# A fused four-layer kernel: early steps, the head of the expert phase and the joints between its batches in another order

## What was changed

- In the scan, `early_tokens` stands ahead of the sparse products of the same step.
- In the head, TensorE gets 8 products without use before `channels(0)`, 8 before the logits of batch 0, 10 before `channels(1..3)` and 8 after them; `channels(1..3)` move behind `largest_all(0)` and write banks of their own. ACT and DVE split the even half of the first exponentials' quarter 0 early (`first`, `exp_lo_half`), DVE spreads its inverse root over the drains and puts the maxima, `under` and `weights` ahead of part of the other normalising, and `unit_hi`/`unit_lo` of batches 1 to 3 are interleaved with the splits.
- In each batch but the last, `divide` of quarter 3 stands ahead of the drain and maxima of the next batch.
- At each joint, `largest_all` moves ahead of `mix(b, 2)`; ACT's `weigh` and DVE's `under` and `weights` move ahead of `out_(b, 3)`.

```diff
@@ -1319,9 +1319,9 @@
                     terms = (2 * h - 26, 2 * h - 25) if h < 29 else ()
+                taken = early_tokens(t - P)
                 for i in terms:
                     sparse(e, i)
-                taken = early_tokens(t - P)
                 if t < S - 1:
@@ -1607,13 +1607,13 @@
              ("load_w load_b2 half ones seed seed_hi seed_in t stat var sd rstd shifted norm sq sqr l2 unit_t unit_hi unit_lo "
-              "log drained top max topc gt gr all below weight exp exp_hi exp_lo tok_hi tokw rowr rows et etd et_dve et_act "
+              "log drained top max topc gt gr all below weight exp exp_hi exp_lo tok_hi tokw rowr rows first et etd et_dve et_act "
               "slot in_dve in_act den den_out hid div gelu out so_act so_dve mix x3 dve").split()}
...
         STATE_BANK = (2, 3, 6, 7)
-        UNIT_BANK = (4, 5)
+        UNIT_BANK = (5, 2, 3, 7)
 
@@ -1700,10 +1700,8 @@
                 pe.wait_ge(s["norm"], b + 1)
-                if b >= 2:
-                    pe.wait_ge(s["unit_lo"], b - 1)
                 for c in range(KC):
-                    t = pe.transpose(bank[UNIT_BANK[b % 2]][:, c * P:(c + 1) * P], k.normed[:, 2 * b + 1, c * P:(c + 1) * P], k.ident[:, :])
+                    t = pe.transpose(bank[UNIT_BANK[b]][:, c * P:(c + 1) * P], k.normed[:, 2 * b + 1, c * P:(c + 1) * P], k.ident[:, :])
                 t.then_inc(s["unit_t"], 1)
@@ -1735,6 +1733,8 @@
                     pe.wait_ge(s["so_dve"], NQ * b)
+                else:
+                    pe.wait_ge(s["unit_lo"], 2 + j)
                 out = bank[2 + j].bitcast(F16)
@@ -1777,6 +1777,8 @@
                     pe.wait_ge(s["div"], n0)
+                else:
+                    pe.wait_ge(s["unit_lo"], B)
                 if q == 0 and b:
@@ -1893,21 +1895,29 @@
 
+            def keep_warm(times):
+                for _ in range(times):
+                    pe.matmul(bank[1][:, 0:D], k.w_cat[:, 0, 0, 0:P], k.w_cat[:, 0, 1, 0:D], start=True, stop=True)
+
             for b in range(B):
...
                 t.then_inc(s["t"], 1)
+            keep_warm(8)
             channels(0)
+            keep_warm(8)
             for q in range(NQ):
                 logits(0, q)
-            for b in range(1, B):
-                channels(b)
-            pe.wait_ge(s["unit_lo"], B)
             pe.wait_ge(s["half"], 1)
...
             largest_all(0)
+            pe.wait_ge(s["drained"], NQ)
+            keep_warm(10)
+            for b in range(1, B):
+                channels(b)
+            keep_warm(8)
 
@@ -1958,10 +1968,10 @@
                 slots_out(b, 3)
+                if more:
+                    largest_all(b + 1)
                 mix(b, 2)
                 conditioned(router)
-                if more:
-                    largest_all(b + 1)
                 mix(b, 3)
@@ -2043,7 +2053,7 @@
                 act.wait_ge(s["unit_t"], b + 1)
-                act.activation(k.unit_parts[:, 0, :, (2 * b + 1) * P:(2 * b + 2) * P], bank[UNIT_BANK[b % 2]][:, 0:D].rearrange("p (c n) -> p c n", c=KC), ACT.Copy).then_inc(s["unit_hi"], 1)
+                act.activation(k.unit_parts[:, 0, :, (2 * b + 1) * P:(2 * b + 2) * P], bank[UNIT_BANK[b]][:, 0:D].rearrange("p (c n) -> p c n", c=KC), ACT.Copy).then_inc(s["unit_hi"], 1)
 
@@ -2095,12 +2105,18 @@
             exps_even(0)
-            for b in range(1, B):
-                unit_hi(b)
+            for q in range(NQ):
+                act.wait_ge(s["exp"], 1)
+                t = act.activation(expl_parts[:, 0, 0, q * 512:(q + 1) * 512], expl[:, 0, q * 512:(q + 1) * 512], ACT.Copy, scale=ESC)
+                if q == 0:
+                    t.then_inc(s["first"], 1)
             exps_odd(0)
             weigh(0)
+            act.wait_ge(s["exp"], 2)
             for q in range(NQ):
-                exp_hi(0, q)
+                act.activation(expl_parts[:, 0, 1, q * 512:(q + 1) * 512], expl[:, 1, q * 512:(q + 1) * 512], ACT.Copy, scale=ESC).then_inc(s["exp_hi"], 1)
+                if q < B - 1:
+                    unit_hi(q + 1)
             for b in range(1, B):
@@ -2137,10 +2153,11 @@
                     exps_odd(b + 1)
+                if more:
+                    weigh(b + 1)
                 out_(b, 3)
...
                 if more:
-                    weigh(b + 1)
                     for q in range(NQ):
@@ -2159,7 +2176,7 @@
                 tokens = slice((2 * b + 1) * P, (2 * b + 2) * P)
-                dve.tensor_tensor(k.unit_parts[:, 1, :, tokens], bank[UNIT_BANK[b % 2]][:, 0:D].rearrange("p (c n) -> p c n", c=KC),
+                dve.tensor_tensor(k.unit_parts[:, 1, :, tokens], bank[UNIT_BANK[b]][:, 0:D].rearrange("p (c n) -> p c n", c=KC),
                                   k.unit_parts[:, 0, :, tokens], ALU.subtract).then_inc(s["unit_lo"], 1)
@@ -2416,28 +2433,43 @@
             ch.link(dve.tensor_scalar(l2[:, own], tmp[:, own], scale[:, 0:1], 1.0 / MSC, ALU.mult, ALU.mult))
-            for _ in inverse_root(dve, ch, rstd[:, others], var[:, others], tmp[:, others]):
-                pass
+            root = inverse_root(dve, ch, rstd[:, others], var[:, others], tmp[:, others])
+
+            def root_steps(n):
+                for _ in range(n):
+                    next(root)
+
+            def exp_lo_half(j):
+                return dve.scalar_tensor_tensor(expl_parts[:, 1, j, 0:512], expl[:, j, 0:512], ESC, expl_parts[:, 0, j, 0:512], ALU.mult, ALU.subtract)
+
+            root_steps(6)
+            drain(0, 0)
+            root_steps(2)
+            drain(0, 1)
+            root_steps(2)
+            drain(0, 2)
             shifted(1)
-            drain(0, 0)
-            normed(1)
-            shifted(2)
-            drain(0, 1)
-            normed(2)
-            shifted(3)
-            drain(0, 2)
-            normed(3)
+            dve.wait_ge(s["first"], 1)
+            exp_lo_half(0)
             drain(0, 3)
             maxima(0)
-            for b in range(1, B):
-                unit_lo(b)
+            shifted(2)
+            shifted(3)
             largest(0)
+            normed(1)
+            normed(2)
             under(0)
-            exp_lo(0, 0)
+            normed(3)
             dve.wait_ge(s["ones"], 1)
             weights(0)
-            for q in range(1, NQ):
-                exp_lo(0, q)
+            dve.wait_ge(s["exp_hi"], 1)
+            exp_lo_half(1).then_inc(s["exp_lo"], 1)
+            unit_lo(1)
+            exp_lo(0, 1)
+            unit_lo(2)
+            exp_lo(0, 2)
+            unit_lo(3)
+            exp_lo(0, 3)
             row_scales(0)
@@ -2492,21 +2524,21 @@
                 out_(b, 1)
+                divide(b, 3)
                 ahead(3)
...
                     maxima(b + 1)
-                divide(b, 3)
                 out_(b, 2)
...
                     largest(b + 1)
+                    under(b + 1)
+                    weights(b + 1)
                 out_(b, 3)
                 if more:
-                    under(b + 1)
                     exp_lo(b + 1, 0)
-                    weights(b + 1)
                     exp_lo(b + 1, 1)
```

## The computation

```python
# GRU: 256 steps in sequence over 4 states of 256 (the scan runs over S)
h_new = (1 - z) * n + z * h
...
# soft MoE, per batch b: N = 256 tokens, E * S = 16 * 128 = 2048 slots
x_ln = (x - mean) / sqrt(var + LN_EPS) * gamma + beta
x_n = _l2norm(x_ln, -1) * scale
logits = einsum('bnd,des->bnes', x_n, _l2norm(mu, 0))
dispatch = softmax(logits, axis=1)                       # over tokens
combine = softmax(logits.reshape(B, N, E * S), axis=-1)  # over slots
slot_in = einsum('bnd,bnes->besd', x_ln, dispatch)
h = gelu(einsum('besd,edh->besh', slot_in, W1) + b1)
slot_out = einsum('besh,ehd->besd', h, W2) + b2
out = einsum('bsd,bns->bnd', slot_out.reshape(B, E * S, D), combine)
```

## Baseline

| | before |
| --- | --- |
| time, median of 3 (us) | 860.03 |
| time of the profiled execution (us) | 859.81 |
| its span (us) | 858.1 |
| mean granted TensorE clock, share of full | 0.979 |
| TensorE busy, share of the span | 92% |
| VectorE (DVE) busy | 65% |
| ScalarE (ACT) busy | 46% |
| the scan's products (L1224), first to last start | 177.2 to 589.9 |
| the head, from the first state transpose to `slots_in` of batch 0 | 591.00 to 612.16 |
| `slots_in` of quarter 0 of batches 1, 2, 3, starts | 659.58, 703.95, 748.36 |

### Profiler output for the unedited kernel

One profiled execution on the slowest core, in us unless ns is written; L12 is line 12 of the kernel. 1 busy time (PEld: TensorE's weight loads), 2 busy tenths in 40 slices (PEclk: granted clock), 3 DMA queues, 4 the chain that ended last, 5 costly groups with the idle time before them and its releaser, 6 DMA issues. The chain is left out here.

```text
span 858.1 us, 33026 instructions
## 1 busy us (share of the span) xinstructions
PE 791.5 (92%) x13580; PEld 599.5 (70%) x13580; DVE 555.9 (65%) x2170; ACT 397.1 (46%) x1695; POOL 171.0 (20%) x361
## 2 busy tenths in 40 slices
PE   5678797899999999999999999998698989898998
PEld 3566644788888888888887777775356666666654
DVE  7999799855555655446654544556766657566487
ACT  5777666633333333343444444444445463643510
POOL 1000000033332324666322232224000000000100
PEclk9999899999999999999999999997799999999999
DMA  9500000010000000000000000002000011010000
GB/s 311 183 0 1 0 1 1 1 28 4 4 3 3 3 3 4 4 3 3 4 3 4 3 4 3 3 4 103 15 12 9 18 30 25 6 21 1 1 26 25
DMA packets 20416, 18.93 MB, mean 22 GB/s; under 512 B 12937, under 2 KB 18297, under 8 KB 19834
## 3 DMA queue, kind: packets, MB, share of 16 engines
q1 hardware_dynamic: 20120, 17.01, 6.4%
q10 hardware_dynamic: 162, 0.01, 0.0%
HBM read 13.86 MB, written 1.05 MB: 17 GB/s over the span
## 5 line engine op out<-in xcount | busy, mean ns | idle before, releaser
L1224 PEld LDWEIGHTS psum<-parts,w_hh_parts 128*128 128x128 f16 x8192 | 226.0, 96 | 57.8 <-DVE parts L1477 55.5
L1224 PE MATMUL psum<-parts,w_hh_parts 128*128 128x4 f16 (+1 forms) x8192 | 248.7, 166 | 3.3 <-DVE parts L1477 1.8
L1165 POOL TENSOR_SCALAR values<-hot,w_both 128x256 f16<-128x256 f16 x256 | 125.1, 489 | 255.8 <-DVE parts L1481 236.3
L1367 ACT ACTIVATE r_gate<-psum 128x8 f32<-128x8 f32 x256 | 46.5, 182 | 203.8 <-PE psum L1224 203.4
L1474 DVE TENSOR_TENSOR_SCAN n_in<-r_gate,psum 128x24 f32<-128x24 f32 x256 | 51.9, 203 | 93.2 <-ACT r_gate L1367 92.4
L1477 DVE TENSOR_TENSOR_SCAN parts<-k_gate,steps 128x24 f16<-128x24 f32 x256 | 54.6, 213 | 77.3 <-ACT steps L1374 77.3
L1236 PE MATMUL psum<-values,hot 128*128 128x256 f16 x512 | 102.1, 284 | 0.0
L1284 PE MATMUL psum<-w_hh_parts 128*128 128x256 f16 x567 | 101.9, 273 | 0.0
L367 PE MATMUL psum<-hit,ones_bf 128*128 128x64 bf16 x1024 | 48.8, 200 | 17.9 <-DVE hit L482 17.8
L615 PE MATMUL psum<-w,w_ih_parts 128*128 128x64 f16 (+2 forms) x612 | 62.0, 231 | 0.3 <-PEq L627 0.3
L1372 ACT ACTIVATE k_gate<-psum 128x8 f32<-128x8 f32 x256 | 46.6, 182 | 32.2 <-PE psum L1224 0.2
(11 more groups left out here) (399 smaller groups left out, 1283.2 us busy)
## 6 DMA issues: line engine op xcount, KB each, us to landing
w<-in_w_dram SPq DMA_DIRECT2D x2, 1024.0 KB, 7.3
mu_unit<-in_mu_dram SPq DMA_DIRECT2D x1, 2048.0 KB, 14.9
bw<-in_bw_dram SPq DMA_DIRECT2D x2, 1024.0 KB, 18.4
moe_w<-in_moe_w_dram SPq DMA_DIRECT2D x2, 1024.0 KB, 5.9
x_tok<-in_x_dram SPq DMA_DIRECT2D x4, 256.0 KB, 3.5
x_chan<-in_x_chan_dram SPq DMA_DIRECT2D x1, 1024.0 KB, 8.9
mu_unit<-hot SPq DMA_TRANSPOSE x64, 2.3
out_dram<-junk SPq DMA_DIRECT2D x8, 128.0 KB, 1.7
```

Source lines behind the costliest of these rows:

```text
L1165: pool.tensor_scalar(values[:, pair % RING, part, :], k.hot[:, 1, n, :], gated_parts[:, part, n, e:e + 1], 0.0, ALU.mult, ALU.add).then_in ...
L1224: return pe.matmul(out, w, state, start=False, stop=last, skip_group_check=True)
```

## Forecast, written ahead of the run

In each of three places another wait was to end last, with DVE the limit in the head. Gains of 3.7 us (joints), 3 us (head) and 0.3 us (steps) sum to 7 us: 853.0 us, between 850.5 and 856.5.

## Measured

Change in run time: -1.3%.

The changed kernel takes 848.43 us (median of 4 runs, 847.46 to 849.73) against 859.97 us before (median of 4, 857.26 to 861.25): 11.5 us less, a ratio of 0.9871 with a 95% interval of 0.9842 to 0.99.

What follows compares the result with a forecast made beforehand.

Steps and rivals of the forecast that it cites:

- The steps: Scan: the swap only reorders fillers, a drain may start a little earlier; 0.3 us gain.
- The head: Head: products without use keep the clock up, token weights come earlier, DVE becomes the limit; 3 us gain.
- The way to a slower kernel: Half-clock head fillers delay batch 0's logits over 1.5 us, late scaling outweighs the joint's gain; about 862.5 us; slower 0.02.
- The joints: Between batches: earlier token weights net about 0.8 us, earlier fourth divide 0.45 us; 1.2 us, three times: 3.7 us.

## Afterwards

### Why the prediction came out as it did

The forecast was 7 us of gain (3.7 at the joints between batches, 3 in the head of the expert phase, 0.3 in the scan's steps); the comparison gave 11.5 us by the medians and 12.3 us between the two profiled executions. The direction and the mechanisms named for the joints and for DVE in the head held; all three terms of the sum were too small, that of the steps by a factor of ten.

**The main cause of the measured outcome** is order: work on DVE, ACT and TensorE that stood ahead of what the next stage waited for was put behind it, in three places; the products without use in the head added at most some 2 us. The parts add up in the traces: the scan went from 411.8 to 408.9 us, the head with the first half of batch 0 from 37.87 to 32.85 us, the three stretches with a joint from 119.5 to 115.1 us together (30.71 + 88.78 and 29.26 + 85.84), which is 12.3 us of 12.3, with 0.9 us more before the scan and 0.9 us less in the last batch as the rest, both not ascribed to the change (the start took 178.0 to 180.4 us in eight traces). Each part, put alone into the kernel before, gave its amount again in the trace: with the swap alone the scan took 408.9 us, with the head alone the head's stretch took 33.14 us, and with the joints alone the three stretches with a joint were 4.4 us shorter.

- **The steps: said 0.3 us, measured 2.9. This is the step that failed.** The forecast said that the swap only reorders fillers and that a drain may start a little earlier, and gave that no path into the scan. But one of the fillers has a reader: the drain of a logit chunk on ACT (0.69 us) and its maxima on DVE (0.42 us each), and DVE then has to compute `n_in` of the next step, through which the scan's chain runs. TensorE's fillers were not on the path; the time at which they released ACT's drain, and through it DVE's maximum, was. With the swap alone the maximum began 0.47 us instead of 0.69 us after the last step's final DVE instruction, and 14 of the 255 distances between steps became shorter, eleven by 0.22 us, together 3.08 us. The time of the whole kernel with the swap alone did not show it (859.85 us against 861.83 us, ratio 0.9977 with an interval of 0.9944 to 1.0011).
- **The head: said 3 us, measured 5.0, the second term that was mis-sized.** That DVE would become the limit held: its copy of the first slots follows its own work with no wait in the kernel after. The size of its spare time was wrong. The forecast summed the waits it saw, 1.78 us and some 3 us, and took off up to 1 us for the first fillers; this leaves 3.8 us, of which it counted 3. In the window from the first state transpose to that copy DVE had been idle 6.5 us of 26.5 and is now idle 2.3 us of 22.0, and the first fillers delayed the first transpose of the normalised tokens by 0.3 us (it starts at 592.24; the whole head is 1.98 us earlier, and 593.91 - 1.98 is 591.93). The copy came 4.5 us earlier, the other 0.5 us of the stretch came behind it.
- **What the fillers are worth.** The forecast hung the head's gain on the clock as well as on the order. With the head's order but no fillers, in the kernel before, the stretch took 34.90 us, so the order gave 3.0 us. What the fillers added is 0.3 to 2.05 us: 2.05 us between this and the changed kernel (32.85 us), both with state transposes of 1.94 us; 1.05 us between the changed kernel run again with and without fillers (32.36 and 33.41 us), and 0.27 us between the latter and the head's part alone (33.14 us), all three with transposes of 1.13 us. In the time of the whole kernel the fillers were not seen (850.93 us with and 850.02 us without). The way to a slower kernel began with fillers at the half clock that push the logits of batch 0 back by over 1.5 us. Slow fillers did occur: the first eight took 1.64 us and the ten behind the logits 2.31 us, where these took 1.04 and 1.26 us in the changed kernel run again. But the logits started 4.6 us after the first state transpose both before and after, and in the changed kernel DVE's copy waited for no filler, since its own work ended later.
- **The joints: said 3.7 us, measured 4.4.** The mechanism held: the token weights come early, the scaling ends later, and the last mix waits for it. That wait is 0.60 us and not 0.8. From the first mix to `slots_in` a joint became 0.94 us shorter, where the forecast counted 0.8, and the 0.45 us ahead of the first mix are gone in full, so a joint gives 1.45 us and not 1.2.
- **The last batch: not in the sum, measured 0.9 us less.** Its code did not change, and in six other executions of that same code it took 108.0 to 110.7 us in five and 112.4 us in one of low clock. The granted clock falls there at other places each time, so this is not counted as a gain.

The range was too narrow: the joints and the head were sized by the waits of a few rows, and the steps by no row at all.

### What to carry to other kernels

Ask of every filler who reads it: a filler on an engine with time to spare can still set when its reader runs, and the reader may sit on an engine of the chain. Here a swap of two fillers in a 1.59 us step gave 0.22 us in most of the steps with a drain (eleven of 16), 2.9 us in all.

When an engine becomes the new limit, take its whole idle time in the stretch from a window of the trace, not from the waits of the few largest rows. Where work is moved ahead of something the current stage needs (here the token weights ahead of the scaling), price both: the joint won 1.69 us of idle TensorE and paid 0.60 us in front of the last mix.

Before a difference of 1 or 2 us between two traces is put down to an edit, look whether the same instructions ahead of the edit took the same time in both. Here 0.81 us of the 1.8 us between the head's part with and without its fillers lay in eight transposes that run ahead of every filler.

### What the runs showed of the hardware

The granted clock at the same instruction differed between executions. The eight state transposes that open the head took 1.94 us in four of the eight profiles and 1.13 us in the other four, and kernels with the same code up to there are found on both sides. The kernel before, and the kernel before with the joints' part alone:

```profile
591.00 1.94 PE L1898 MATMUL psum<-ident,steps 128*128 128x128 f32 x8 [0.98 <-PEq L1111]
```

```profile
593.73 1.13 PE L1898 MATMUL psum<-ident,steps 128*128 128x128 f32 x8 [0.98 <-PEq L1111]
```

The changed kernel took 1.94 us for them in its first profile and 1.13 us in its second. The Trainium skill, "TensorE: Matmul & The Clock Gate", Part 1 (The HAM clock gate), "What's actually happening", says that the activity window behind the clock is free-running and does not restart with the kernel, so the same kernel meets the change of clock at different matmuls; the 1.94 and 1.13 us at the same transposes agree with that. What a filler buys has to be read over several executions.

TensorE lost its clock also where it was busy all the time. In the profile of the changed kernel run again, a window of the scan (us; PE, PEld, DVE, ACT, POOL, then granted clock, DMA share, GB/s):

```profile
540.00:569.00 29.00, 29.00 (x525) 23.20 (x524) 10.40 (x56) 8.68 (x54) 6.41 (x14) 0.54 0.01 3
```

TensorE was busy in all 29.00 us and was granted 0.54 of the clock; a step there took 2.24 us, as the starts of the scan's products in the timeline show, in place of 1.59 us, and the scan 416.9 us in place of 408.9:

```profile
555.83 1.04 PE L1224 MATMUL psum<-parts,w_hh_parts 128*128 128x4 f16 x32
...
558.07 1.04 PE L1224 MATMUL psum<-parts,w_hh_parts 128*128 128x4 f16 x32
```

That execution took 856.04 us, 5.1 us above the median. The profile of the changed kernel without fillers shows the same (its scan took 420.6 us). Two of the four profiles of kernels with the swap in the scan have such a stretch and none of the four without it. The times of all executions point the same way: of 33 executions of kernels with the swap seven had a mean granted clock of 0.962 or less and took 859.09 to 871.37 us, and of 68 executions of kernels without it, in the same two comparisons as the parts, none fell below 0.972. So the long falls were seen only with the swap. Why, no run shows, and for the unprofiled executions it is not shown in which stage the clock fell; but the 2.9 us that the swap gains in the scan are less than such an execution loses (its scan took 8.0 us longer in the profile above).
